# Two packed arrays of constants and input x issued ahead of the adjacency blocks on one queue

## What was changed

The four loads of x and all constants are issued by SyncE ahead of the blocks. The constants come in two arrays, zero-padded on the host to 128 partitions: `staged` (128 x 1024 floats, used once, in scratch space) and `consts` (128 x 704 floats). With them go the two memsets of wc. A Sqrt of a small tile, at the start of ScalarE's program, loads that function's table; VectorE waits for it before the weights.

```diff
-        w0 = sb("w0", [C, C])
-        wc = [sb("wc1", [P, G]), sb("wc2", [P, G])]
+        consts = sb("consts", [P, C + P + 2 * G])
+        w0 = consts[:C, :C]
+        ident = consts[:, C:C + P]
+        wc = [consts[:, C + P + i * G:C + P + (i + 1) * G] for i in range(2)]
...
-        fold_l = part[:C, 10, :2 * C].rearrange("p (l c) -> p l c", l=2)
-        fold_r = part[:C, 11, :6 * C].rearrange("p (l c) -> p l c", l=2)
-        bias_raw = part[:, 12, :].rearrange("p (l c) -> p l c", l=2)
+        staged = part[:, 10:12, :].rearrange("p a b -> p (a b)")
+        fold_l = staged[:C, :2 * C].rearrange("p (l c) -> p l c", l=2)
+        fold_r = staged[:C, 2 * C:8 * C].rearrange("p (l c) -> p l c", l=2)
+        bias_raw = staged[:, 8 * C:].rearrange("p (l c) -> p l c", l=2)
...
-        CONSTS = 12
+        CONSTS = 2
 
         @block.sync
         def _(sp):
+            for b, (lo, hi) in enumerate(FIRST):
+                sp.dma_start(x1[:, lo:hi, :, :], x[:, lo:hi, :, :]).then_inc(x_in[b], 16)
+                if b == 0:
+                    sp.dma_start(staged, staged_in).then_inc(consts_in, 16)
+                    sp.dma_start(consts[:, :], consts_in_).then_inc(consts_in, 16)
             for load in LOADS:
...
         @block.scalar
         def _(act):
-            for b, (lo, hi) in enumerate(FIRST):
-                act.dma_start(x1[:, lo:hi, :, :], x[:, lo:hi, :, :]).then_inc(x_in[b], 16)
-                if b == 0:
-                    for dst, src in ((w0[:, :], w0_in), (fold_l[:, 0, :], wf_in[0, :, :]), (fold_l[:, 1, :], wf_in[1, :, :]),
...
-                                     (ident[:, :], ident_in)):
-                        act.dma_start(dst, src).then_inc(consts_in, 16)
+            act.wait_ge(zeroed, 1)
+            nc.scalar.activation(st[:, 1, :], st[:, 0, :], ACT.Sqrt).then_inc(table_in, 1)
...
         def _(dve):
+            nc.vector.memset(st[:, 0, :], 1.0).then_inc(zeroed, 1)
             nc.vector.memset(y[:, :C], 0.0)
...
-            nc.vector.memset(bias[1][:, :, :].bitcast(f32), 0.0)
-            nc.vector.memset(wc[0][C:, 3 * C:], 0.0)
-            nc.vector.memset(wc[1][:C, 3 * C:], 0.0).then_inc(zeroed, 1)
+            nc.vector.memset(bias[1][:, :, :].bitcast(f32), 0.0).then_inc(zeroed, 1)
...
                 dve.wait_ge(consts_in, 16 * CONSTS)
-                dve.wait_ge(zeroed, 1)
+                dve.wait_ge(zeroed, 2)
+                dve.wait_ge(table_in, 1)
```

More of the change, by code:

```diff
@@ L205, in run, with build @@
             self.free["pe"] = min((x for x in waits if now < x < NEVER), default=now)
-def build(nc, blocks, x, w0_in, wf_in, wi_in, wh_in, bias_in, ident_in, out):
+def build(nc, blocks, x, consts_in_, staged_in, out):
     f32, f32r = mybir.dt.float32, mybir.dt.float32r
@@ L231, in build @@
         pairs = y[:, C:].rearrange("p (b k s c) -> p b k s c", b=NB, k=KT, s=2)
-        w0 = sb("w0", [C, C])
-        wc = [sb("wc1", [P, G]), sb("wc2", [P, G])]
+        consts = sb("consts", [P, C + P + 2 * G])
+        w0 = consts[:C, :C]
+        ident = consts[:, C:C + P]
+        wc = [consts[:, C + P + i * G:C + P + (i + 1) * G] for i in range(2)]
         bias = [sb("bias1", [P, 2, G], f32r), sb("bias2", [P, 2, G], f32r)]
         ones = sb("ones", [P, P], f32r)
-        ident = sb("ident", [P, P])
         agg = sb("agg", [C, B])
@@ L286, in build @@
         zeroed = sem("zeroed")
+        table_in = sem("table_in")
         bias_hi = sem("bias_hi")
@@ L613, in project @@
                 for i in range(KT):
-                    last = nc.tensor.matmul(ps_x[:, i, :], agg[:, i * P:(i + 1) * P], w0[:, :], start=True, stop=True)
+                    last = nc.tensor.matmul(ps_x[:, i, :], agg[:, i * P:(i + 1) * P], w0, start=True, stop=True)
                 last.then_inc(e1_out, 1)
@@ L626, in turn @@
                     if product == 2:
-                        last = nc.tensor.transpose(ps_t[:C, i * P:(i + 1) * P], pairs[:, row, i, 1, :], ident[:, :])
+                        last = nc.tensor.transpose(ps_t[:C, i * P:(i + 1) * P], pairs[:, row, i, 1, :], ident)
                     else:
                         at = (row * KT + i) * 2 * C
-                        last = nc.tensor.transpose(ps_t[:, i * P:(i + 1) * P], y[:, at:at + 2 * C], ident[:, :])
+                        last = nc.tensor.transpose(ps_t[:, i * P:(i + 1) * P], y[:, at:at + 2 * C], ident)
                 last.then_inc(g_turn, 1)
@@ L679, in biases @@
         return a
+    consts = np.zeros((P, C + P + 2 * G), np.float32)
+    consts[:C, :C] = np.asarray(L0_gnn_weight)
+    consts[:, C:C + P] = np.eye(P, dtype=np.float32)
+    consts[:C, C + P:C + P + G] = hidden(L1_gnn_whh1)
+    consts[C:, C + P + G:] = hidden(L1_gnn_whh2)
+    staged = np.zeros((P, 2 * B), np.float32)
+    staged[:C, :C] = np.asarray(L1_gnn_W1).T
+    staged[:C, C:2 * C] = np.asarray(L1_gnn_W2).T
+    staged[:C, 2 * C:5 * C] = np.asarray(L1_gnn_wih1).T
+    staged[:C, 5 * C:8 * C] = np.asarray(L1_gnn_wih2).T
+    for first in (0, 32):
+        staged[first:first + 2, 8 * C:8 * C + G] = biases(L1_gnn_bih1, L1_gnn_bhh1)
+        staged[first:first + 2, 8 * C + G:] = biases(L1_gnn_bih2, L1_gnn_bhh2)
     blocks = lay(np.asarray(adj).reshape(NB, B, NB, KT, P).transpose(0, 2, 4, 3, 1)).reshape(NB, NB, P, KT * B)
@@ L685 @@
         "x": lay(np.asarray(x).reshape(NB, KT, P, C).transpose(2, 0, 1, 3)),
-        "w0": lay(L0_gnn_weight),
-        "wf": lay(np.stack([np.asarray(L1_gnn_W1).T, np.asarray(L1_gnn_W2).T])),
-        "wi": lay(np.stack([np.asarray(L1_gnn_wih1).T, np.asarray(L1_gnn_wih2).T])),
-        "wh": np.stack([hidden(L1_gnn_whh1), hidden(L1_gnn_whh2)]),
-        "bias": np.stack([biases(L1_gnn_bih1, L1_gnn_bhh1), biases(L1_gnn_bih2, L1_gnn_bhh2)]),
-        "ident": np.eye(P, dtype=np.float32),
+        "consts": consts,
+        "staged": staged,
     }
```

## The program it belongs to

```python
h = relu(layernorm(x))                       # x: 8192 x 64
x = x + (adj @ h) @ weight                   # adj: 8192 x 8192, f32
h = relu(layernorm(x))
# two gated graph layers; each reads adj again
def ggc(h, adj, W, wih, whh, bih, bhh):
    m  = adj @ (h @ W)
    gi = m @ wih.T + bih
    gh = h @ whh.T + bhh
    r, z = sigmoid(i_r + h_r), sigmoid(i_z + h_z)
    n = tanh(i_n + r * h_n)
    return (1 - z) * n + z * h
x = x + relu(ggc2(relu(ggc1(h))))
```

## The kernel as it stood

| | |
|---|---|
| time, median of 3 runs | 1492.41 us (1492.17 to 1492.73) |
| profiled execution, its own time | 1493.09 us |
| its span in the trace | 1491.2 us |
| TensorE busy (PE) | 1445.6 us, 97% |
| VectorE busy (DVE) | 527.9 us, 35% |
| ScalarE busy (ACT) | 63.0 us, 4% |
| mean DMA rate | 370 GB/s |
| mean granted TensorE clock | 0.994 of full |

### Its profile

The page is one execution under the profiler, slowest core; times in us unless marked ns, Lnnn a source line. Parts: engine busy times, 40 slices in busy tenths (PEclk is TensorE's granted clock), DMA queues, the critical chain, the costliest instruction groups (busy, mean ns, idle before and its releaser), DMA issues.

```text
span 1491.2 us, 15932 instructions
## 1 busy us (share of the span) xinstructions
PE 1445.6 (97%) x6724; PEld 523.9 (35%) x6724; DVE 527.9 (35%) x931; ACT 63.0 (4%) x123; POOL 0.2 (0%) x4
## 2 busy tenths in 40 slices
PE   2899999999999999999999999999999999999997
PEld 0233333333333333333343333333333333333454
DVE  4422121221212322333677432342250414141777
ACT  1000000000000000000010000000000000000132
POOL 0000000000000000000000000000000000000000
PEclk9999999999999999999999999999999999999999
DMA  9999999999999999999799999999999999999930
GB/s 377 421 421 421 418 395 399 370 417 364 411 374 370 394 384 378 369 358 352 273 352 421 422 421 390 390 357 366 412 360 375 398 363 416 355 415 365 409 120 29
DMA packets 78694, 551.91 MB, mean 370 GB/s; under 512 B 8984, under 2 KB 11552, under 8 KB 11808
## 3 DMA queue, kind: packets, MB, share of 16 engines
q1 hardware_dynamic: 77328, 548.44, 92.3%
q10 hardware_dynamic: 1296, 2.45, 0.4%
HBM read 548.76 MB, written 2.10 MB: 369 GB/s over the span
## 4 chain that ended last, share of the span: by engine, by line
PE 94%; DVE 4%; DMA 1%; ACT 1%; ACTq 0%; issue 0%; DVEq 0%
PE acc L600 52%; PE acc L605 35%; PE ps_g L642 3%; PE ps_g L638 1%; PE ps_y L614 1%; DMA ident<-in_ident 1%; PE ps_t L627 1%; ACTq L348 0%; DVE mt L485 0%; ACT rz L377 0%; PE ps_t L630 0%; DVE mt L464 0%; DVE part L412 0%; DVE part L414 0%; DVE y L422 0%
## 5 line engine op out<-in xcount | busy, mean ns | idle before, releaser
L600 PE MATMUL acc<-raw,y 128*64 128x512 f32 x3616 | 787.5, 593 | 0.0
L605 PE MATMUL acc<-raw,y 128*64 128x512 f32 x2528 | 563.7, 599 | 10.9 <-DVE y L422 10.9
L600 PEld LDWEIGHTS acc<-raw,y 128*64 128x64 f32 x3616 | 257.3, 137 | 505.3 <-issue 504.2
L605 PEld LDWEIGHTS acc<-raw,y 128*64 128x64 f32 x2528 | 179.1, 138 | 364.7 <-issue 347.2
L464 DVE TENSOR_TENSOR part<-acc,part 64x512 f32<-64x512 f32 x181 | 123.9, 685 | 245.1 <-PE acc L605 220.4
L465 DVE COPY part<-acc 64x512 f32<-64x512 f32 x19 | 13.0, 684 | 334.7 <-PE acc L600 331.5
L474 DVE TENSOR_TENSOR part<-acc,part 128x512 f32<-128x512 f32 x91 | 62.9, 692 | 171.8 <-PE acc L600 171.8
L485 DVE TENSOR_TENSOR part<-acc,part 64x512 f32<-64x512 f32 x173 | 119.6, 691 | 6.0
L642 PE MATMUL ps_g<-wc,mt 128*128 128x256 f32 x256 | 60.5, 379 | 0.0
L642 PEld LDWEIGHTS ps_g<-wc,mt 128*128 128x128 f32 x256 | 48.5, 190 | 8.0
L371 ACT COPY mt<-ps_t 64x512 f32<-64x512 f32 x32 | 18.5, 579 | 500.7 <-PE ps_t L627 477.4
(11 more groups left out here) (53 smaller groups left out, 225.7 us busy)
## 6 DMA issues: line engine op xcount, KB each, us to landing
raw<-in_blocks SPq DMA_DIRECT2D x521, 1024.0 KB, 9.4
out_x<-x SPq DMA_DIRECT2D x16, 128.0 KB, 1.7
x<-in_x ACTq DMA_DIRECT2D x1, 1024.0 KB, 26.3
x<-in_x ACTq DMA_DIRECT2D x1, 512.0 KB, 21.9
x<-in_x ACTq DMA_DIRECT2D x1, 384.0 KB, 18.6
x<-in_x ACTq DMA_DIRECT2D x1, 128.0 KB, 5.7
wc<-in_wh ACTq DMA_DIRECT2D x2, 64.0 KB
part<-in_wi ACTq DMA_DIRECT2D x2, 48.0 KB
```

Of the source, the lines that this page charges most:

```text
L600: last = nc.tensor.matmul(bank[side, :], pairs[:, u["k"], kt, half, :], moving, start=opens and kt == 0, stop=closes and kt == KT - 1)
L605: last = nc.tensor.matmul(bank[side, :], pairs[:, u["k"], kt, half, :], moving, start=opens and kt < 2, stop=closes and kt >= KT - 2)
```

## Forecast, written ahead of the run

TensorE's wait for y was to give way to a wait for blocks: 8 us of slack, less 1.3 us padding and near 1 us signalling, leaves 6.5 us; 1492.4 - 6.5 = 1486.0 us, range 1484.0 to 1489.0.

## On the chip

Change in run time: -0.26%.

The kernel after takes 1489.2 us (median of 8 runs, 1487.88 to 1489.89) against 1492.45 us before (8 runs): a ratio of 0.9974, 95% interval 0.9965 to 0.9983. The change is faster, by about half of the 6.5 us that were forecast; the time lies 0.2 us above the forecast range of 1484.0 to 1489.0 us. The profiled execution took 1489.48 us, with a span of 1487.4 us (before: 1491.2 us).

The account below looks back on a forecast made before the run.

Parts of the forecast that it names:

- y and the constants would come some 16 us earlier: Front: constants there near 6 us, VectorE's weights and y forward by about 16 us, last y at 36 us, not 52.
- only part of it could be had: Front: TensorE then waits for blocks instead of y, so of the 16 us only 8 us of slack can be had.
- near 10 as forecast: Front: 2.98 MB ahead of the blocks at about 0.42 MB/us takes 7 us, so all x lands near 10 us.
- 6.5 us of the slack of 8 would be left: First double product: 8 us of slack less 1.3 us of padding and near 1 us of signalling; start near 91 us.
- near 1 us until the 32nd block is signalled: Before the first double product: near 1 us taken off the 8 us of slack for signalling its block.
- the rest would shift with the first double product: After the first double product: all shifts by 6.5 us, as a double product takes 3.5 us per 2.5 us of transfer.
- TensorE's gaps between blocks would not drop it to the half clock for long: Single products at the front: strongest way to slower, 1517 us if all 31 ran at half clock; slower given 0.03.
- the 1 or 2 us of half clock that were allowed for: Single products at the front: at half clock TensorE would have no gaps, so 1 or 2 us of it at most.

## Review

### Why the prediction was right in direction and too large in size

The forecast was 1486.0 us (1484.0 to 1489.0), 6.5 us less than before; the time fell by 3.2 us, to 1489.2 us. The main cause is that y and the constants came 17 us earlier while the blocks came no earlier: the first double product then waited for the 32nd block and started 5.1 us earlier. Of these 5.1 us the profiled execution lost 1.26 us again at its end, at the half clock.

**That y and the constants would come some 16 us earlier, and that only part of it could be had: right, and the main cause.** The last rows of y came at 35.45 us (forecast 36) and no longer at 52.47, yet TensorE reached its first double product at 92.40 us, against 97.52 before: 5.1 us. Its single products waited for blocks, 19.3 us in all, 8.2 of them for the first one. This is shown from both sides. With y later by 8 us (packed constants issued beside the blocks) that product started at 92.34 us all the same; with 1.05 MB more on the queue ahead of the blocks it started at 94.98 us, 2.58 us later, and the kernel took 1491.74 us. The gain at the front ends where the 32nd block is signalled. The last of x landed near 12 us and not near 10 as forecast, which cost nothing, since VectorE took it up at 23.13 us only.

**That 6.5 us of the slack of 8 would be left: mis-sized; it was 5.1 us.** The bytes were sized well: 33.47 MB of blocks by 90 us are 31.9 blocks, so the 32nd was moved at about 90.2 us, as forecast. The term that failed is "near 1 us until the 32nd block is signalled": TensorE went on at 92.40 us, 2.2 us after that. So the sum is 8.0 us of slack, less 0.7 us by which the 32nd block was moved later than before (89.5 us), less 2.2: 5.1 us. The four variants of the changed kernel, whose first double product waited for its block as well, give 1.9 to 2.4 us by the same sum, which counts bytes of all blocks under way, so that it holds the later blocks' head start as well as the signal. The Trainium skill, "DMA: Bandwidth & Descriptors", section "Anatomy of one DMA", puts a fixed cost of about 2.0 us on a transfer, most of it the confirmation of the last byte, measured on another issuing path; the 2.1 us from issue to landing of the first 128 KB of x agree in size. The slack itself was read from one execution, of 1493.09 us, and its 6.5 us were taken off a median of 1492.4 us. A second look at the kernel before, of 1492.3 us, had its first double product at 96.69 us and its 32nd block moved at 89.4 us by the same sum: 7.3 us of slack, and not 8.

**That the rest would shift with the first double product: wrong by 1.26 us in the profiled execution.** Up to 1242 us the shift was 5.05 us, but the span was shorter by 3.8 us only. After a wait of 2.47 us near the end TensorE ran at a mean granted clock of 0.59, and a gate product took 3.15 us where the same product took 1.89 us before. With matmuls put into the last two waits they took 1.89 us each, the span was 1485.8 us and the time 1488.03 us (median), against 1489.2 us without. The forecast looked for the half clock at the front, and not at the end, where TensorE is on the critical path with waits of 2.5 and 1.6 us. Not every execution seems to have lost this: of the 8 runs of the changed kernel three have spans of 1485.8 to 1486.3 us, as short as with the waits filled, and five have 1487.0 to 1487.8. Whether the change makes the loss more frequent, or met it by chance, the runs don't settle.

**That TensorE's gaps between blocks would not drop it to the half clock for long: right, though its start was slow for longer than allowed for.** From 27 to 92 us, with gaps of 0.55 us every 2.49 us, the single products took 1.94 us each, at a granted clock of 1.00; the first one before the change took 3.54 us. The first two products after the change did run at that slow pace, behind a wait of 8.2 us: TensorE's weight loads came 0.85 us apart until 20.15 us and 0.43 us apart from 20.79 us on, though the granted clock reads 1.00 for the whole of it. That is more than the 1 or 2 us of half clock that were allowed for, and it cost nothing, as from 27 us on TensorE waited for blocks again.

**What the parts of the change are worth.** Packing is what pays. Packed constants issued beside the blocks, without the new order and without the early table load, gave 1487.88 us. The new order without the packing gave 1493.48 us, no gain (ratio 1.0001): sixteen issues in a row kept the DMA at 39 to 101 GB/s for 9 us, and TensorE had the first block at 18.53 us in place of 15.01. The early load of the square root's table is on no path that sets the end, since y has 8 us to spare: without it and with the packed constants beside the blocks y came 8 us later at no cost. In the kernel before the last constant took 15.59 us from its issue at 7.33 us, on a queue of 1296 packets that ran beside the queue of the blocks. Packed and on the same queue, now of 864 packets, the last constants were issued at 1.65 us and there at 13.72: of the 9.2 us won, 5.7 are the earlier issue. The Trainium skill, "DMA: Bandwidth & Descriptors", section "Queues, rings and completion order", says that a DMA engine takes turns between queues packet by packet; the traces fit that, in that the first 128 KB of x took 5.7 us beside the blocks and 2.1 us ahead of them.

### What to carry to other kernels

When a wait at the front is taken away, find the next thing that TensorE needs there and when it is signalled: here at most 8 of 17 us could be had, and 2.2 us from the last byte to TensorE's start have to go off that. Packing many small loads into few paid here in either order, while sixteen small loads ahead of the stream put its first issue back from 3.53 us (six loads) to 8.82 us. A wait of 2.5 us on TensorE at the end of a kernel can cost a product at half clock, here 0.9 to 1.7 us of delay; a few unused matmuls in the wait took that away. Read slack and time from the same execution: two looks at one kernel differed by 0.8 us at the point from which the slack was read.

### What the runs showed of the hardware that was not expected

Waits of 2.47 to 2.50 us were followed by a fall to the half clock, within the gate step behind them, in four kernels (3.15 us for 1.89 us of work in the changed one), and a wait of 2.50 us by none in two executions of the kernel before. The times of one kernel in one series lay 1.1 to 3.4 us apart. A stream of 1 MB transfers ran at 421 GB/s for over 60 us, and a TensorE that waited 0.55 us for nearly each of its blocks kept the full clock from 27 to 92 us. From the last byte of the 32nd block, by the bytes moved of all blocks, to the start of its product it took 1.9 to 2.4 us in five kernels.
